# First token halves of four experts between the last attention steps, and transposed router logits

### What is the reference?

```python
x = x + cross_attention(layernorm(x), ctx)       # 16 heads of 16, 257 keys
x = x + self_attention(layernorm(x))             # 16 heads of 64, rope, 32 tokens each
x = x + ffn(layernorm(x))

# ffn:
probs = softmax(xf @ router_w + router_b)        # 64 experts
tw, ti = top_k(probs, 8); tw = tw / sum(tw)
routed = sum over e of cw[e] * (silu(xf @ w1[e] + b1[e]) @ w2[e] + b2[e])   # 64 wide
shared = sum over 2 of silu(xf @ sw1 + sb1) @ sw2 + sb2                      # 512 wide
layernorm: (x - m) / sqrt(v + eps)
```

### Which lines change?

The first token half of experts 0 to 3 (before: of 0 and 1) is computed between the last steps of self attention, and for experts 0 and 1 the output half also. The router logits are made once for all tokens with the router weights stationary and 512 tokens streaming, are copied out, and are transposed back. ScalarE takes the inverse square root as exp(-0.5 ln v), from the table set that holds both, in place of Sqrt and VectorE's reciprocal, and tables are loaded by explicit instructions. Tiles 4 to 6 are normalised in one piece, the mixing of the last tile uses other PSUM banks, and buffers are laid out anew. The core of the diff:

```diff
-X3 = ((0, range(0, 4), 1), (1, range(0, 4), 6), (0, range(4, TT - 1), 6), (1, range(4, TT - 1), 3),
-      (0, range(TT - 1, TT), 6), (1, range(TT - 1, TT), 3))
-EARLY = ((0, 0), (1, 0), (0, 1), (1, 1))
+X3 = ((0, range(0, 4), 1), (1, range(0, 4), 6), (0, range(4, TT - 1), 7), (1, range(4, TT - 1), 3),
+      (0, range(TT - 1, TT), 7), (1, range(TT - 1, TT), 3))
+HIDDEN = ((0, 0), (1, 0), (2, 0), (3, 0), (0, 1), (1, 1), (2, 1), (3, 1))
+NE = 4
...
+                nc.scalar.activation(lnv[:, lo:hi], vare[:, lo:hi], ACT.Ln).then_inc(s["ln_ready"], 1)
+                act.wait_ge(s["ln_ready"], norms[0])
+                nc.scalar.activation(rstd0[:, lo:hi], lnv[:, lo:hi], ACT.Exp, scale=-0.5).then_inc(s["std_ready"], 1)
...
             tile_step(5, 1)
-            load_table(ACT.Sqrt)
             norm_std(0, TT // 2)
-            load_table(ACT.Exp)
             tile_step(6, 0, nxt2=False)
             act.wait_ge(s["frow_ps"], 1)
             nc.scalar.activation(fcol[:], ps[:, 7, 0:NFR], ACT.Copy).then_inc(s["fcol_ready"], 1)
             stream_hi(0)
             stream_hi(1)
             heads_t(TT - 1)
-            load_table(ACT.Sqrt)
-            norm_std(TT // 2, TT - 2)
-            load_table(ACT.Exp)
             own_scores(TT - 1)
             mixed_hi(TT - 2)
             exps(TT - 1)
-            load_table(ACT.Sqrt)
-            norm_std(TT - 2, TT - 1)
-            mixed_hi(TT - 1, 4)
-            stream_hi(2)
-            stream_hi(3)
-            norm_std(TT - 1, TT)
-            load_table(ACT.Silu)
-            stream_hi(4)
-            stream_hi(5)
 
             def silu_half(n, par, i, count):
 
-                act.wait_ge(s["hbias_ready"], n + 1)
...
+            def early_half(n, i):
+                c = HIDDEN.index((n, i))
+                if n >= 2:
+                    act.wait_ge(s["hl_ready"], HIDDEN.index((n - 2, i)) + 1)
+                silu_half(n, n % 2, i, c)
+                if n >= 2:
+                    act.wait_ge(s["y_done" if i else "y_half"], n - 1)
+                hidden_half(n % 2, i, s["silu_done"], c)
+
+            nc.scalar.preload_act_table_set(SILU_SET)
+            early_half(0, 0)
+            early_half(1, 0)
+            nc.scalar.preload_act_table_set(EXP_SET)
+            mixed_hi(TT - 1, (5, 7))
+            norm_std(TT // 2, TT - 1)
+            stream_hi(2)
+            stream_hi(3)
+            norm_std(TT - 1, TT)
+            nc.scalar.preload_act_table_set(SILU_SET)
+            stream_hi(4)
+            stream_hi(5)
+            early_half(2, 0)
+            early_half(3, 0)
+            early_half(0, 1)
+            early_half(1, 1)
+            act.wait_ge(s["lgT_ps"], 1)
+            for i in range(2):
+                ins = nc.scalar.activation(lgT[i * E:(i + 1) * E], ps[0:E, LTB[i]], ACT.Copy)
+            ins.then_inc(s["lgT_ready"], 1)
+            early_half(2, 1)
+            nc.scalar.preload_act_table_set(EXP_SET)
+            act.wait_ge(s["router_step"], 3)
+            nc.scalar.activation(pr[:], lg[:], ACT.Exp).then_inc(s["rexp_ready"], 1)
+            nc.scalar.preload_act_table_set(SILU_SET)
+            early_half(3, 1)
+            for n in range(NE, NE + 2):
...
-            third_norm(TT // 2, TT - 2)
+                nc.vector.tensor_scalar(hbias[n][:], fcol[:, n + NE:n + NE + 1], 0.0, None, ALU.add).then_inc(s["hbias_ready"], 1)
+            def hidden_lo_half(par, i, count):
+
+                cols = slice(i * HT, (i + 1) * HT)
+                dve.wait_ge(s["hh_ready"], count + 1)
+                nc.vector.tensor_tensor(h_lo[par][:, cols], hid[par][:, cols], f32(h_hi[par][:, cols]), ALU.subtract)\
+                  .then_inc(s["hl_ready"], 1)
+
+            def early_lo(n, i):
+                hidden_lo_half(n % 2, i, HIDDEN.index((n, i)))
+
             below_max(TT - 1)
             mixed_lo(TT - 2)
             dve.wait_ge(s["ao_ps"], TT - 1)
             probabilities(TT - 1)
+            early_lo(0, 0)
             add_out(TT - 2, 1)
-            third_norm(TT - 2, TT - 1)
-            mixed_lo(TT - 1, 4)
+            third_norm(TT // 2, TT - 1, lambda: mixed_lo(TT - 1, (5, 7)))
+            early_lo(1, 0)
...
+            early_lo(2, 0)
+            early_lo(3, 0)
+            early_lo(0, 1)
+            early_lo(1, 1)
...
+            early_lo(2, 1)
+            router[0]()
+            early_lo(3, 1)
+            router[1]()
+            for n in range(NE, NS):
                 hidden_lo(n, n % 2)
                 hidden_bias(n + 2, n % 2)
-                if n - 2 < len(router):
-                    router[n - 2]()
+                if n == NE:
+                    router[2]()
...
-            def logits(t):
+            def logits():
                 for c in range(KD):
-                    x = (slice(None), c, slice(t * P, (t + 1) * P))
-                    ins = parts(ps[:, LGB, t * E:(t + 1) * E], (xT_hi[x], rw_hi[:, c]), (xT_lo[x], rw_lo[:, c]), c == 0, c == KD - 1)
-                return ins
+                    for n, (w, x) in enumerate(((rw_hi, xT_hi), (rw_hi, xT_lo), (rw_lo, xT_hi))):
+                        for i in range(2):
+                            ins = nc.tensor.matmul(ps[0:E, LTB[i]], w[:, c], x[:, c, i * HT:(i + 1) * HT],
+                                                   start=c == 0 and n == 0, stop=c == KD - 1 and n == 2)
+                ins.then_inc(s["lgT_ps"], 1)
+
+            def logits_t():
+                pe.wait_ge(s["lgT_ready"], 1)
+                for t in range(TT // 2):
+                    ins = nc.tensor.transpose(ps[:, LGB, t * P:(t + 1) * P], lgT[:, t * P:(t + 1) * P], ident[:])
+                ins.then_inc(s["lg_ps"], 1)
 
...
-            pe.wait_ge(s["fcol_ready"], 1)
             head_mix(TT - 2, 0, False)
             pe.wait_ge(s["sc_ready"], TT)
             pe.wait_ge(s["w1_ready"], 2)
             hidden_half(1, 1, 0)
             head_out(TT - 2, 1)
-            pe.wait_ge(s["rw_ready"], 1)
-            for t in range(TT // 2 - 1):
-                logits(t)
-            head_mix(TT - 1, 1, False, 4)
+            pe.wait_ge(s["silu_done"], 1)
+            pe.wait_ge(s["w1_ready"], 3)
+            hidden_half(0, 2, 0)
+            head_mix(TT - 1, 1, False, (5, 7))
+
+            def out_half(n, r, i, first=False, last=False):
+                par = r % 2
+                cols = slice(i * HT, (i + 1) * HT)
+                pe.wait_ge(s["hl_ready"], HIDDEN.index((n, i)) + 1 if isinstance(n, int) and n < NE else n * 2 + i + 1)
+                for m in range(KD):
+                    w = slice(m * P, (m + 1) * P)
+                    ins = parts(ps[:, 4 + 2 * m + i], (w2_hi[r][:, w], h_hi[par][:, cols]), (w2_lo[r][:, w], h_lo[par][:, cols]),
+                                first, last)
+                return ins
+
+            pe.wait_ge(s["w2_ready"], 1)
+            out_half(0, 0, 0, first=True).then_inc(s["y_half"], 1)
+            pe.wait_ge(s["x2_ready"], TT - 1)
+            head_out(TT - 1, 1)
             stream_t(2)
             stream_t(3)
-            pe.wait_ge(s["x2_ready"], TT - 1)
-            head_out(TT - 1, 1)
-
-
-            logits(TT // 2 - 1)
-            pe.wait_ge(s["x3T_ready"], 4)
-            for t in range(TT // 2, TT - 1):
-                logits(t)
+            pe.wait_ge(s["w2_ready"], 2)
+            out_half(1, 1, 0).then_inc(s["y_half"], 1)
             stream_t(4)
             stream_t(5)
+            pe.wait_ge(s["silu_done"], 2)
+            pe.wait_ge(s["w1_ready"], 4)
+            hidden_half(1, 3, 0)
             pe.wait_ge(s["x3T_ready"], len(X3))
             pe.wait_ge(s["x2_ready"], TT)
             hidden_half(0, 0, 1)
             hidden_half(1, 1, 1)
-            logits(TT - 1).then_inc(s["lg_ps"], 1)
+            pe.wait_ge(s["rw_ready"], 1)
+            logits()
+            pe.wait_ge(s["silu_done"], HIDDEN.index((0, 1)) + 1)
+            hidden_half(0, 2, 1)
+            logits_t()
+            pe.wait_ge(s["silu_done"], HIDDEN.index((1, 1)) + 1)
+            hidden_half(1, 3, 1)
 
...
-            for n in range(RING):
-                hidden(n + 2, (n + 2) % RING)
-                if n == 0:
-                    pe.wait_ge(s["router_step"], 1)
-                expert_out(n, n, first=n == 0)
+            pe.wait_ge(s["router_step"], 1)
+            out_half(0, 0, 1, first=True).then_inc(s["y_done"], 1)
+            out_half(1, 1, 1).then_inc(s["y_done"], 1)
+            expert_out(2, 2)
+            hidden(4, 0)
+            expert_out(3, 3)
+            hidden(5, 1)
```

More of the change, by code:

```diff
@@ L41 @@
 NBR = 3 * KD + HP
-LN_STEPS = 7
+LN_STEPS = 6
+EXP_SET, SILU_SET = "natural_log_exp_and_others", "silu_and_others"
 PIECE_BANK = (6, 7, 0, 1, 0, 1)
-X3 = ((0, range(0, 4), 1), (1, range(0, 4), 6), (0, range(4, TT - 1), 6), (1, range(4, TT - 1), 3),
-      (0, range(TT - 1, TT), 6), (1, range(TT - 1, TT), 3))
-EARLY = ((0, 0), (1, 0), (0, 1), (1, 1))
```

(104 more changed lines are left out.)

6 lines of the change are left out of this document (removed).

### What does the profiler show before the change?

How to read it: one execution, slowest core, us unless ns; L and a number is a source line. 1 busy time by engine, 2 the same in 40 slices (tenths; PEclk the granted TensorE clock), 3 DMA queues, 4 the chain that set the end, 5 groups by cost and what they waited for, 6 DMA issues and landing times.

```text
span 651.7 us, 13316 instructions
## 1 busy us (share of the span) xinstructions
PE 619.0 (95%) x4260; PEld 525.3 (81%) x4260; DVE 494.7 (76%) x899; ACT 336.6 (52%) x780; POOL 404.5 (62%) x425
## 2 busy tenths in 40 slices
PE   4999999999999978799999988999999999999997
PEld 4888888888888867688888876888888888888884
DVE  6588888888888876977887778556677777777773
ACT  3666676666666640433344456464444444444441
POOL 2376756565769894455555783047777777777950
PEclk9899999999999998989999998899999999999999
DMA  6212112212112001100000001002975555656501
GB/s 216 106 50 72 49 53 67 72 50 72 49 48 72 16 0 46 36 1 2 1 0 1 17 1 49 0 18 66 213 175 139 143 138 142 145 145 145 129 2 64
DMA packets 37821, 45.78 MB, mean 70 GB/s; under 512 B 6218, under 2 KB 29348, under 8 KB 37668
## 3 DMA queue, kind: packets, MB, share of 16 engines
q1 hardware_dynamic: 37796, 45.46, 26.2%
HBM read 44.14 MB, written 1.31 MB: 70 GB/s over the span
## 4 chain that ended last, share of the span: by engine, by line
PE 78%; DVE 10%; ACT 4%; POOL 4%; issue 2%; DMA 1%; DVEq 0%; SPq 0%; ACTq 0%; POOLq 0%
PE ps L1229 20%; PE ps L1230 19%; PE ps L1231 19%; PE ps L1297 5%; PE ps L1309 4%; PE ps L1324 4%; ACT sc L691 2%; PE ps L1266 2%; PE ps L1445 2%; PE ps L1455 2%; DVE rsin L984 1%; DVE rcos L979 1%; POOL probs L411 1%; DVE oT_lo L1020 1%; DMA w_raw<-in_L_xattn_wq 1%
## 5 line engine op out<-in xcount | busy, mean ns | idle before, releaser
L502 POOL TENSOR_TENSOR w_hi<-w_raw,ones 128x256 fp32r<-128x256 f32 x80 | 76.2, 952 | 72.5 <-PE ps L1231 72.5
L1159 DVE TENSOR_TENSOR h_lo<-hid,h_hi 128x512 fp32r<-128x512 f32 x80 | 72.4, 945 | 62.5 <-ACT h_hi L783 62.5
L411 POOL TENSOR_TENSOR probs<-probs,rsum 128x512 f32<-128x512 f32 x32 | 48.4, 1511 | 64.7 <-DVE rsum L886 64.7
L783 ACT ACTIVATE h_hi<-hid 128x512 fp32r<-128x512 f32 x80 | 46.3, 624 | 81.0 <-PE ps L1231 78.6
L504 POOL TENSOR_TENSOR w_lo<-w_raw,w_hi 128x256 fp32r<-128x256 f32 x80 | 83.6, 1046 | 6.3
L606 ACT ACTIVATE probs<-ps,nmax 128x257 f32<-128x257 f32 x128 | 59.0, 474 | 36.8 <-DVE nmax L873 36.8
L1175 DVE TENSOR_TENSOR hid<-hid,cwb 128x512 f32<-128x512 f32 x64 | 71.9, 1160 | 0.8 <-ACT hid L773 0.6
L773 ACT ACTIVATE hid<-ps,hbias 128x512 f32<-128x512 f32 x80 | 54.9, 688 | 33.6 <-PE ps L1231 30.7
L490 POOL TENSOR_TENSOR rot<-rcos,rbias 128x512 f32<-128x512 f32 x28 | 36.0, 1285 | 56.1 <-DVE rcos L979 56.1
L1229 PE MATMUL ps<-xT_hi,w_hi 128*128 128x512 f32 x160 | 63.9, 399 | 3.9 <-ACT sc L691 3.1
L1230 PE MATMUL ps<-xT_lo,w_hi 128*128 128x512 f32 x160 | 63.9, 399 | 0.0
(11 more groups left out here) (215 smaller groups left out, 1766.9 us busy)
## 6 DMA issues: line engine op xcount, KB each, us to landing
cwb<-cw_scratch SPq DMA_DIRECT2D x64, 256.0 KB, 4.0
c_raw<-in_ctx SPq DMA_DIRECT2D x32, 256.0 KB, 2.7
w_raw<-in_L_ffn_w SPq DMA_DIRECT2D x64, 128.0 KB, 3.5
wraw<-in_L_attn_qkv_w SPq DMA_DIRECT2D x24, 128.0 KB, 2.1
w_raw<-in_L_ffn_sw SPq DMA_DIRECT2D x16, 128.0 KB, 2.5
resid<-in_x SPq DMA_DIRECT2D x2, 512.0 KB, 4.0
w_raw<-in_L_attn_qkv_b SPq DMA_DIRECT2D x1, 1024.0 KB, 5.0
wraw<-in_L_attn_out_w SPq DMA_DIRECT2D x8, 128.0 KB, 2.0
```

The lines of the kernel that those rows point to most:

```text
L411: nc.gpsimd.tensor_tensor(pair, pair, rsum[:, 0:2].unsqueeze(2).to_broadcast([P, 2, KC * P]), ALU.mult)\
L502: nc.gpsimd.tensor_tensor(hi, raw, one, ALU.mult).then_inc(s["ffn_hi_ready"], 1)
L783: nc.scalar.activation(h_hi[par][:, i * HT:(i + 1) * HT], hid[par][:, i * HT:(i + 1) * HT], ACT.Copy)\
L1159: nc.vector.tensor_tensor(h_lo[par][:, cols], hid[par][:, cols], f32(h_hi[par][:, cols]), ALU.subtract)\
```

### What were the times without the change?

| | |
|---|---|
| median of three executions | 649.34 us (648.5 to 651.04) |
| profiled execution, its own time | 653.46 us |
| its span in the trace | 651.7 us |
| TensorE busy | 619.0 us, 95% of the span |
| weight loads busy | 525.3 us, 81% |
| VectorE, ScalarE, GpSimd busy | 494.7, 336.6, 404.5 us |
| mean granted TensorE clock | 0.983 |
| chain that ended last | TensorE 78%, VectorE 10%, ScalarE 4%, GpSimd 4% |

### What was predicted before the run?

TensorE was taken to bound the kernel where the change acts, neither full nor always at high clock. Terms 2.5 + 2.1 + 2 - 1.5 = 5.1 us, plus about 1 us guessed, took 649.3 to 643.5 us, range 639 to 647.5.

### What happened to the run time?

Run time stayed within half a per cent, down by 0.48%.

| | before | after |
|---|---|---|
| median of twenty executions | 651.13 us (648.33 to 652.31) | 646.88 us (645.04 to 651.66) |
| ratio after to before | | 0.9952 (95% interval 0.9933 to 0.9970) |
| profiled execution, its own time | 653.46 us | 648.29 us |
| span in the trace | 651.7 us | 646.1 us |
| mean granted TensorE clock in that trace | 0.983 | 0.991 |

The kernel is about 0.5% faster: 3 us by the ratio, 4.25 us by the medians, 5.6 us between the two traces. The profiled execution of before lies 2.3 us above its median, that of after 1.4 us above its own, so the traces show a somewhat larger difference than the medians.

What follows compares the result with a forecast made beforehand.

Steps and rivals of the forecast that it cites:

- faster by more than 0.5%: Whole kernel: the outcome given chance 0.72, against 0.21 for within 0.5% and 0.07 for slower.
- the second half of the kernel keeps its pace: Second half of the kernel: claimed unchanged in speed, so no term in the sum.
- 1 us for table changes at the other normalisations: Normalisations other than the one ahead of the scores: about 1 us saved by fewer ScalarE table changes, a guess.
- The wait for the scores: TensorE before expert 1's first half, waiting for ScalarE's scaled scores: 2.5 of 3.12 us were to go.
- A new wait of about 1.5 us before the last tile's transposes: Last tile, add to transposes (2.8 us): only expert 1's output half (1.4 us) covers it, costing about 1.5 us.
- The router form: Router logits: 48 narrow matmuls (about 5.3 us) become 12 wide (2.8 us) plus transposes (0.4 us), 2.1 us less.
- The clock: TensorE between last attention tile and first experts: 2 of the 4.1 us lost at low granted clock come back.
- The filling by expert halves: Gaps between the last attention steps: expert work moved forward fills them but is no saving of itself.

### Why was the prediction right in direction and where it failed?

The forecast was 643.5 us, 5.8 us below the 649.34 us that three executions of before had given. Measured were 646.88 us beside 651.13 us, 4.25 us by the medians and 0.48% (0.30 to 0.67%), about 3 us, by the ratio, where faster by more than 0.5% had been called the likeliest case.

The main cause of what was measured: the change saved about 2.7 us of work and waiting and some 3 us at the low clock, and moved addresses took about 2 us of it back. An estimate that sets the clock aside shows it: span times mean granted clock of each execution (it also takes off low clock that fell into waits). That is 640.2 us in the mean of 44 executions of the kernel before and 640.0 us in that of the twenty of the changed kernel, so at equal clock the change gained next to nothing. With an unused 8-byte tile that brings the old addresses back, the changed kernel took 643.56 us (four executions), and the estimate is 637.9 us; the kernel before with the same shift of addresses took 652.88 us, and the estimate is 642.1 us. The mean granted clock rose from 0.986 to 0.991, worth 3.4 us of 650.

- **The step that failed: that the second half of the kernel keeps its pace.** It lost 1.5 us in the traces. Dropping the 8-byte tile that had served the table changes moved the experts' weights by 32 bytes, off a multiple of 128, and each expert went from 5.54 to 5.58 us. The unused tile in its place brought 5.54 us back; the same shift put into the kernel before made its experts 5.58 us and the kernel 0.19% slower (0.00 to 0.38%). Of the operands of the hidden halves only the weights had moved, so it is their place that counts, as far as these runs tell.
- **A term without a source: 1 us for table changes at the other normalisations**, a guess. No run shows it. The changed kernel reaches the stretch of the change 1.6 us ahead, but the trace before had one more episode of low clock up to there, worth 1.7 us. With all such losses ahead of it taken off (busy time times what was not granted), the two traces with the old normalisation get there at 382.9 and 383.7 us, the six with the new one at 383.1 to 384.7 us.
- **The wait for the scores** was to shrink by 2.5 us: it went from 3.12 to 0.59 us. The reason, table changes and a normalisation step ahead of the scores, held in both parts: with the new normalisation alone in the old order the wait was 1.87 us. The Trainium skill's page "ScalarE: Activation LUTs", section "What ACT_TABLE_LOAD costs", gives about 1,283 ns for the load itself; the traces here agree, with 1.28 us each.
- **A new wait of about 1.5 us before the last tile's transposes** was foreseen: there and just behind it TensorE waits 2.57 us where it was 1.02. Two waits of 0.38 and 0.59 us in place of one of 0.60 were not counted, so idle time shrank by 0.6 us, where 1.0 us had been forecast.
- **The router form** was to save 2.1 us and did: 3.2 us, where the old form at the same place took 5.3 us.
- **The clock** was to give back 2 us. In the stretch the two traces lost 4.8 us before and 1.7 us after, 3.1 us less. With the old order it was lost in a second trace as well (4.2 us); in the two further traces of the changed kernel that differ in padding alone it was full throughout. The size was underestimated; the direction held.

So 2.1 us of router work, about 3.1 us at the low clock and 0.6 us of waiting make up the gain in the stretch, 5.8 us by this sum and 5.5 us between the same points of the work; 1.5 us go back in the expert loop. The 4.0 us that are left are close to the medians' 4.25 us. That the two traces differ by 5.6 us, nearly the forecast, is luck: the other 1.6 us is the one more episode of low clock in the trace before (told in the last section).

The filling by expert halves is needed, though it saves little against before: with one hidden and two output halves put behind the attention steps the kernel took 653.14 us, slower than before, since three waits grew by 4.3 us and the clock fell behind the longest. It replaces router matmuls that had stood in those places. And with the router in its old form at the new place the kernel took 651.35 us, as before. What stays open is what exactly lowers the clock in that stretch: it fell behind the 3.1 us waits of the old order, not behind the 1.9 us wait of the old order with the new normalisation, in two of four traces behind the 2.6 us wait of the new one, and also behind router matmuls of 64 columns without any wait.

### What carries over to other kernels?

When work is moved into gaps, ask what filled those gaps before; the sum is the work that got cheaper and the idle time that is left, not the gaps that were filled. Look at the addresses too: a removed 8-byte tile cost 1.5 us in a loop whose instructions the diff doesn't touch, so compare one period of every untouched loop before and after, and hold the layout fixed when parts of a change are compared. A stretch that waits can cost twice, by its wait and by the clock behind it, so read the granted clock beside every wait.

### What did the runs show of the hardware?

- **A matmul's pace went with the start address of its weights.** With the tokens at a multiple of 128 bytes, 12 matmuls of 512 columns took 2.74 us with the weights at a multiple of 128 (228 ns each), and 2.79 to 2.80 us (233 ns) with them 64 or 96 bytes past one, at full clock. The buffers of other engines moved along with the weights, so no run isolates the weights from those. The output halves, whose activations lay 64 bytes past, took 2.80 us with well-placed weights too. The Trainium skill's page "TensorE: Matmul & The Clock Gate", section "Wait — 56ns, not 53.3ns?", states 215.7 ns from start to start for 512 columns at the full clock; no pace of these matmuls came down to that, and the measurement decides here.
- **The clock drops differ from one execution to the next with the same work.** The windows from 244 to 248 us behind the end of cross attention, ahead of the change, in the kernel before and then in the changed one:

```profile
244.00:248.00 4.00, 4.00 (x23) 4.00 (x22) 1.28 (x4) 0.00 (x0) 0.88 (x2) 0.57 0.02 4
```

```profile
244.00:248.00 4.00, 4.00 (x36) 4.00 (x35) 1.83 (x5) 0.00 (x0) 1.00 (x2) 1.00 0.01 4
```

  TensorE waited 2.1 us ahead of both; 1.7 us of clock were lost in one only (4.00 x 0.43). Of the later traces, the changed kernel with the old addresses was low there too, the old one with shifted addresses was not. Such episodes go with the spread of the times: of the twenty executions of the changed kernel those with a mean granted clock of 0.985 or 0.986 took 650.4 to 651.7 us, those with 0.994 or 0.995 took 645.0 to 646.8 us.
